# Where two layer norms are scaled: from VectorE to GpSimd

### Which function is being tuned?

```
x = x + gnn(layernorm(x), adj)          # relu(x W_upd + mean over neighbours of x W_msg + bias)
x = x + ffn(layernorm(x), ...)          # 4 heads x 4 experts of causal attention over 512 rows,
                                        # gated mix, layer norm, small MLP, layer norm, gate

def layernorm(x):                       # the two norms of the change, over 128 features
    m = mean(x, axis=-1); v = var(x, axis=-1)
    return (x - m) / sqrt(v + 1e-5)
```

### What does the change do?

The four scalings of each norm are issued by GpSimd in the slot of its root, right behind it. VectorE's slots for them are empty. Each scaling counts up GpSimd's semaphore, and TensorE's transposes wait for the fourth. The operation and its operands are the same.

```diff
-        g_pool = Steps(sem("prep_pool"), ("rs", "rs2"))
+        g_pool = Steps(sem("prep_pool"), ("rs", "xn0", "xn1", "xn2", "xn3", "rs2", "xm0", "xm1", "xm2", "xm3"))
...
+            def normalise(b, src, rs_step):
+                pool.wait_ge(g_pool.sem, g_pool.after(b, rs_step))
+                held(pool)
+                for c in range(C):
+                    pool.tensor_scalar(xn[:, c, :], src[:, c, :], mv[:, c, 0:1], rs[:, c:c + 1],
+                                       ALU.subtract, ALU.mult).then_inc(g_pool.sem, 1)
...
                         if ph.prep and at == POOL_AT["rs"]:
                             pool.wait_ge(g_dve.sem, g_dve.after(v + 1, "var"))
                             power(g_pool, rs[:], ve[:])
+                            normalise(v + 1, xin, "rs")
                         if ph.prep and at == POOL_AT["rs2"]:
                             pool.wait_ge(g_dve.sem, g_dve.after(v + 1, "var2"))
                             power(g_pool, rs[:], ve[:])
+                            normalise(v + 1, x2, "rs2")
...
                     elif name == "xnT":
-                        pe.wait_ge(g_dve.sem, g_dve.after(v + 1, "xn"))
+                        pe.wait_ge(g_pool.sem, g_pool.after(v + 1, "xn3"))
...
                     elif name == "xn2T":
-                        pe.wait_ge(g_dve.sem, g_dve.after(v + 1, "xn2"))
+                        pe.wait_ge(g_pool.sem, g_pool.after(v + 1, "xm3"))
...
-                def normalise(b, src, two):
-                    dve.wait_ge(g_pool.sem, g_pool.after(b, "rs" + two))
-                    for c in range(C):
-                        i = nc.vector.tensor_scalar(xn[:, c, :], src[:, c, :], mv[:, c, 0:1], rs[:, c:c + 1],
-                                                    ALU.subtract, ALU.mult)
-                    i.then_inc(g_dve.sem, 1)
...
-                    if at == VECTOR_AT["xn"]:
-                        normalise(b, xin, "")
...
-                    if at == VECTOR_AT["xn2"]:
-                        normalise(b, x2, "2")
```

More of the change, by code:

```diff
@@ L403, in build @@
         khi_done = sem("k_high")
-        g_dve = Steps(sem("prep_vector"), ("stats", "aggr", "var", "xn", "deg0", "rec0", "gs0", "agg0", "deg1", "rec1",
-                                           "gs1", "agg1", "x2", "stats2", "aggr2", "var2", "xn2", "nz"))
+        g_dve = Steps(sem("prep_vector"), ("stats", "aggr", "var", "deg0", "rec0", "gs0", "agg0", "deg1", "rec1",
+                                           "gs1", "agg1", "x2", "stats2", "aggr2", "var2", "nz"))
         g_act = Steps(sem("prep_scalar"), ("adj", "h0", "h1"))
-        g_pool = Steps(sem("prep_pool"), ("rs", "rs2"))
+        g_pool = Steps(sem("prep_pool"), ("rs", "xn0", "xn1", "xn2", "xn3", "rs2", "xm0", "xm1", "xm2", "xm3"))
         x_dve = Steps(sem("mix_vector"), ("zr", "lg", "lgb", "lmax", "lsub", "lsum", "lrec", "lw", "lw2"))
```

### What does the profiler show before the change?

One profiled execution on the slowest core, in us unless ns is written; L12 is line 12 of the kernel. 1 busy time (PEld: TensorE's weight loads), 2 busy tenths in 40 slices (PEclk: granted clock), 3 DMA queues, 4 the chain that ended last, 5 costly groups with the idle time before them and its releaser, 6 DMA issues.

```text
span 1253.1 us, 30462 instructions
## 1 busy us (share of the span) xinstructions
PE 1115.6 (89%) x9492; PEld 644.7 (51%) x9584; DVE 970.0 (77%) x2173; ACT 636.3 (51%) x1330; POOL 594.5 (47%) x475
## 2 busy tenths in 40 slices
PE   4789899999999999999999999999999999998823
PEld 2446464555656455555655455565545555554412
DVE  3577767787878888887888878787888888777476
ACT  1245554645555555545555564555556555554411
POOL 2012352636464564547455463646456454747321
PEclk8789999999999999999999999999999999999956
DMA  3342333333413333241423323241333322130000
GB/s 108 96 125 73 107 81 95 83 104 80 119 49 97 93 82 95 79 115 46 131 66 87 102 67 107 77 120 50 96 93 83 95 80 74 53 101 7 19 17 17
DMA packets 81894, 102.37 MB, mean 82 GB/s; under 512 B 11700, under 2 KB 61364, under 8 KB 81844
## 3 DMA queue, kind: packets, MB, share of 16 engines
q1 hardware_dynamic: 81844, 101.72, 29.1%
HBM read 63.41 MB, written 23.07 MB: 69 GB/s over the span
## 4 chain that ended last, share of the span: by engine, by line
PE 63%; DVE 20%; issue 8%; ACT 2%; DVEq 1%; POOL 1%; POOLq 0%; ACTq 0%
PE O L708 10%; PE MX L678 9%; PE ST L693 8%; PE SH L744 6%; PE SH L715 4%; PE SH L789 4%; PE MX L682 3%; PE SH L761 3%; PE SH L756 3%; PE SH L736 3%; DVE mx L1027 2%; PE ST L696 2%; DVE xn L1045 2%; PE SH L778 2%; DVE zr L1145 2%
## 5 line engine op out<-in xcount | busy, mean ns | idle before, releaser
L1027 DVE TENSOR_REDUCE mx<-MX 128x1 f32<-128x384 f32 (+3 forms) x704 | 430.9, 637 | 113.5 <-PE MX L682 99.1
L886 ACT ACTIVATE PT<-ST 128x512 f32<-128x512 f32 (+1 forms) x704 | 361.3, 558 | 135.5 <-PE ST L696 131.9
L558 POOL TENSOR_TENSOR psum<-PT 128x768 f32<-128x768 f32 x128 | 229.8, 1816 | 178.6 <-ACT PT L886 172.3
L678 PE MATMUL MX<-KT,QT 96*128 96x512 f16 (+3 forms) x1024 | 255.8, 303 | 19.8 <-DVE mx L1027 15.9
L693 PE MATMUL ST<-QT,KT 98*128 98x512 f16 (+1 forms) x704 | 236.4, 364 | 4.3 <-ACT PT L886 2.0
L708 PE MATMUL O<-PT,V 128*32 128x512 f32 (+3 forms) x2048 | 181.8, 444 | 16.4 <-ACT PT L886 16.0
L678 PEld LDWEIGHTS MX<-KT,QT 96*128 96x128 f16 x1024 | 91.6, 98 | 158.8 <-issue 65.1
L682 PE MATMUL MX<-maskneg,identb 128*128 128x128 bf16 (+2 forms) x676 | 162.1, 240 | 0.0
L618 POOL TENSOR_TENSOR trs<-tve,mhalf 128x16 f32<-128x16 f32 x30 | 87.3, 2912 | 146.2 <-DVE tve L1183 144.9
L696 PE MATMUL ST<-masknegT,identb 128*128 128x128 bf16 (+1 forms) x640 | 147.8, 231 | 0.0
L618 POOL TENSOR_TENSOR rs<-ve,mhalf 128x4 f32<-128x4 f32 x32 | 32.6, 1018 | 195.3 <-DVE ve L1040 195.3
(11 more groups left out here) (179 smaller groups left out, 1701.0 us busy)
## 6 DMA issues: line engine op xcount, KB each, us to landing
QT<-q_scratch SPq DMA_DIRECT2D x128, 256.0 KB, 3.8
adj_i<-adj SPq DMA_DIRECT2D x16, 1024.0 KB, 6.4
q_scratch<-qhi SPq DMA_DIRECT2D x64, 128.0 KB
q_scratch<-qlo SPq DMA_DIRECT2D x64, 128.0 KB
mrep<-nonzero_scratch SPq DMA_DIRECT2D x64, 128.0 KB
xin<-x SPq DMA_DIRECT2D x16, 256.0 KB, 3.0
x2ring<-x SPq DMA_DIRECT2D x16, 256.0 KB, 2.5
KT<-khi SPq DMA_DIRECT2D x128, 32.0 KB, 3.1
```

The costliest lines, as they stand in the source:

```text
L558: pool.tensor_tensor(psum[:, e0:e0 + ne], first, second, ALU.add).then_inc(added, 1)
L678: nc.tensor.matmul(MX[:, mx_bank(n, pos), i * w:i * w + w], QT[0:96, n, e0 + i, P * c:P * c + P], KT[0:96, n, 0:w], start=(i == 0), stop=F ...
L886: nc.scalar.activation(PT[:, n % 2, a:a + ne * w], ST[:, (11 * n + c) % 2, 0:ne * w], ACT.Exp, scale=SCALE).then_inc(exp_done, 1)
L1027: nc.vector.tensor_reduce(mx[:, n % 2, e0:e0 + ne, c], tile, AX.X, ALU.max).then_inc(mx_free, 1)
```

### How long did it take before?

| what | value |
|---|---|
| time, median of 3 runs | 1256.2 us (1253.69 to 1256.59) |
| the profiled execution | 1255.02 us, span 1253.1 us |
| busy over the span | TensorE 1115.6, VectorE 970.0, ScalarE 636.3, GpSimd 594.5 us |
| busy from 562 to 634 us, one batch of 72 us | TensorE 68.36, VectorE 59.62, ScalarE 39.55, GpSimd 38.75 us |
| scalings of the first norm, 64 on VectorE | 344 ns each (median) |
| scalings of the second norm, 64 on VectorE | 907 ns each (mean), 334 to 1849 ns, 54.2 us in all |
| chain of work that ended last | 63% TensorE, 20% VectorE; the scalings (L1045) 2% |

### What was predicted before the run?

TensorE was taken to set the pace, busy 68.36 us of a 72 us batch. A likeliest gain of 0.7 us a batch, 11 us over 16 batches, made 1256.2 - 11, rounded to 1245 us, range 1232 to 1260.

### What happened to the run time?

New time over old: 1.0571, so slower.

The kernel became slower: 1326.9 us (median of 6, 1324.1 to 1328.2) against 1255.1 us (median of 6), a ratio of 1.0571 with a 95% interval of 1.0555 to 1.0587, or 71.8 us more. The prediction was 1245 us, with a range of 1232 to 1260.

A forecast was written before the change was run, and what follows sets the result against it.

The forecast's parts named there:

- TensorE sets the pace: In one batch of 72 us TensorE is busy for 68.36 us, so VectorE's relief gives back at most 3.6 us.
- the stand named: Behind the second norm's scalings VectorE's maxima come late; TensorE stands 0.62 us for a bank of scores, which goes away.
- as much again behind it: Small waits behind TensorE's 0.62 us stand perhaps save as much again; estimate 0.4 to 1.2 us a batch, likeliest 0.7.
- A scaling of 128 columns takes 0.35 us on GpSimd: Both norms on GpSimd: 0.35 us a scaling, 1.4 us for four, estimated from an add and a select.
- that just fits: First norm: root ends at 525.67, scalings near 527.1, and TensorE takes the result at 527.67 us.
- The sums of the second norm's slot start 0.8 us later: Second norm on GpSimd: scalings end near 623.1, two sums start 0.8 us later, 2.2 us of idle time remains behind.
- The fill may lose a microsecond: Before the first batch, where nothing overlaps, the change may lose a microsecond.
- The strongest way to end slower: GpSimd scalings take 0.9 us; first norm 1.6 us late, sums 3 us late; 1280 us. Slower by over 0.3%: 0.16.

### Why was the prediction wrong?

**Main cause.** A scaling of 128 columns takes 797 ns on GpSimd, where 350 ns had been forecast. With the first norm alone on GpSimd its four scalings take 3.61 us together and end 1.78 us after TensorE wants them, in most batches. TensorE waits, which costs 2.0 us a batch, and mostly then runs for 3.4 us at a granted clock of 0.57, which costs 1.5 us more. This half costs 43 us by itself (1298.4 against 1255.5 us) and 36 us on top of the other half (1301.3 against 1265.1 us); with the same work on GpSimd, but 1.7 us of TensorE's other matmuls ordered ahead of the transposes, the 1298.4 us become 1264.0 us.

A second, separate cause is the code. VectorE's loop had moved in its program by 40 instructions, and was fetched anew at each of ten turns: 50 more instruction packets, and a stand of VectorE of 3.1 us each. Putting the loop back, with 40 dummy instructions ahead of it, took the changed kernel from 1326.9 to 1301.3 us.

The costs hide one another. In the changed kernel the long wait of TensorE and the low clock stand at the turn (3.40 us, then a clock of 0.71), and the transposes soon after wait only 0.69 us. Added one after the other they make up the whole: the second norm's scalings 9.6 us, the first norm's on top of them 36.2 us, the moved loop on top of both 25.6 us, together 71.4 of the 71.8 us. Each for itself in the kernel before they cost 10, 43 and 51 us, 104 together.

Point by point:

- *TensorE sets the pace, so VectorE's relief is worth at most 3.6 us a batch.* Right. VectorE lost 44 us of busy time, and TensorE's waits for the maxima fell by 10.3 us (15.9 to 5.6), 0.6 us a batch: just the stand named. The "as much again behind it" did not show.
- *A scaling of 128 columns takes 0.35 us on GpSimd.* This is the step that failed. It was worked out from a select of 128 columns at 294 ns and an add at 486 ns; measured were 797 ns, more than the add with two full inputs. A scaling with two per-partition scalars and two operations is not of the form of either row, and four in a row hang on the guess: 3.2 us, not 1.4. Against VectorE the traces give 797 to 344 ns, 2.3 times, for this one-input operation of 128 columns.
- *In the first norm the scalings end 0.6 us before TensorE wants them: that just fits.* It followed from the 0.35 us. The place was right and its slack of half a microsecond too: it was named as the point where a slower scaling would bite, 1.6 us late at 0.9 us a scaling; 1.78 us was measured. Some 0.5 us of this came from one scaling of the four, which was stretched to 1.28 us at most in the loop while VectorE added two tensors of SBUF (`ty`): the first norm's four took 3.61 us, the second norm's 3.14 us. The scalings with the first norm alone on GpSimd:

```profile
L624 POOL TENSOR_SCALAR xn<-xin,mv,rs x64: 786/792/1279, 7.4 to 1072.7; 128x128 f32<-128x128 f32 x64
```

  (durations in ns: least, median and most; in the changed kernel the most is 1522 ns, once, in the fill). In the batch shown above, the third scaling starts at 620.20 us, beside `ty` (620.13 to 620.81 us), and takes 1.28 us; the first, second and fourth, from 618.64, 619.42 and 621.46 us on, take 0.79 to 0.80 us.
- *The sums of the second norm's slot start 0.8 us later, and GpSimd has 2.2 us of idle time behind them.* The delay was off, the idle time was there (2.21 us). The sums started 587.10 - 583.78 = 3.3 us after the root's end, where it had been 0.7, and this 2.7 us used the idle time up: TensorE waits 1.4 us a batch for `h1m`, the product that GpSimd makes behind the sums. The idle time was also no full slack, as TensorE now came earlier. The second norm alone cost 9.6 us net of what the maxima won.
- *The fill may lose a microsecond.* Too small: the fifth root of the first norm starts at 245.27 us after the change and at 237.81 before, 7.5 us later.
- *The strongest way to end slower: 0.9 us a scaling, about 1.5 us a batch lost net, 1280 us.* The mechanism was right and the size too small. Without the stands at the turns the changed kernel took 1301.3 us. What was left out is the clock: with the first norm alone on GpSimd a wait of 1.78 us cost 3.5 us a batch (75.17 against 71.65 us), 1.5 us of it because the granted clock fell to 0.57 for the 3.4 us behind it. It was given a chance of 0.16, which was too low for a kernel that hangs on a duration that no row has.
- *What was not thought of at all* is that taking instructions out of an engine's program moves its loop. With a loop of 456 instructions in the changed kernel VectorE stood 3.1 us at each of ten jumps back, and with 40 dummy instructions ahead of the loop not once; with 80 ahead of the loop of the kernel before, whose scalings are all on VectorE, it stood at each of ten again. With the stands came 71 and 72 instruction packets of some 8 KB, without them 21 and 22.

### What carries over to other kernels?

Before work is moved to another engine, look for a row of the very same form of instruction on that engine; if there is none, price it above the dearest near row, and set that against the slack of whoever takes the result. A wait of a TensorE that is otherwise always busy may cost double (3.5 us for 1.78 here), since the clock can fall behind it (to 0.57 for 3.4 us here): price it by the time from batch to batch, not by the wait. Where an engine's program has a long loop (456 instructions here), a change of its place by 40 instructions can add a stand at each turn (3.1 us here); "issue" as the reason for a stand at the jump and a higher count of instruction packets (71 in place of 21) give it away, and dummy instructions ahead of the loop test it in one run.

### What did the runs show of the hardware that was not expected?

- 40 semaphore increments ahead of VectorE's loop took the changed kernel from 1326.9 to 1301.3 us; in the kernel before 40 did nothing (1254.1 us) and 80 cost 51 us (1307.1 against 1256.3 us).
- The mean granted clock between 200 and 1150 us differs by kernel. The kernel with the first norm alone on GpSimd, whose batches take 75.17 us:

```profile
200.00:1150.00 950.00, 883.09 (x7539) 504.46 (x7612) 739.84 (x1621) 504.36 (x1058) 531.38 (x429) 0.98 0.30 84
```

  The same with the transposes ordered later:

```profile
200.00:1150.00 950.00, 897.74 (x7835) 516.35 (x7910) 767.88 (x1669) 523.33 (x1099) 551.31 (x440) 1.00 0.30 86
```

- A group of VectorE that the change did not touch grew threefold: the comparison `nzf`, from 516 ns before to this after. It now falls beside GpSimd's sums (1.68 us from 587.51 on, the sums from 587.10 to 590.86 us), where before it came behind them (0.41 us from 627.59 on, the sums until 625.87 us) and the second norm's scalings ran beside them (3.70 us for four):

```profile
L1206 DVE TENSOR_SCALAR nzf<-fxT 128x512 f32<-128x512 f32 x15 | 22.9, 1525 | 0.2 <-ACT fxT L952 0.2
```
